# The copy of a block's sums one chunk later in ScalarE's order, in a graph aggregation with an expert layer

### Which function is being tuned?

```python
x = x + relu(concat(LN(x), adj @ LN(x)) @ gnn_weight + gnn_bias)
h = LN(x)
H = gelu(h @ W1 + b1)                          # 8192 x 512
probs = softmax(H @ Wg + bg)                   # 8 experts
e = argmax(probs)
x = x + probs[e] * (H @ Wd[e] + bd[e])         # per row, its own expert
```

### Which lines change?

On ScalarE the copy of the finished sums moves from chunk 1 to chunk 2, the normalisation from 7 to 8, the high part of the normalised rows from 10 to 11, the first two gelus from 13 to 14; behind the last block the copies of `wd` move from 1 to 2. On VectorE the residual moves from chunk 4 to 5, where the statistics already are; the scalars, row scalars and low part move by one. On TensorE the transposes of the sums, the transposes of the normalised rows and the first two hidden products move by one; the last two stay at chunk 13. Routing, gate and scatter stay, and so do the pieces of stage two that the loop behind the last block places by chunk number.

```diff
--- before.py
+++ after.py
@@ -386,13 +386,13 @@
 
             def behind(q, s, c):
 
-                if c == 1:
+                if c == 2:
                     aggregate_copy(q, s)
-                if c == 7:
+                if c == 8:
                     block_norm(q, s)
-                if c == 10:
+                if c == 11:
                     ln_hi(q)
-                if c == 13:
+                if c == 14:
                     gelu(q, 0)
                     gelu(q, 1)
                 if c == 15:
@@ -556,17 +556,16 @@
                 nc.vector.tensor_copy(rows[:, s, :, D + 1], nm[:, 0, :])
 
             def behind(q, s, c, xcount):
-                if c == 4:
+                if c == 5:
                     dve.wait_ge(xg_in[s], xcount)
                     residual(q, s)
-                if c == 5:
                     dve.wait_ge(x2_done, q + 1)
                     ln_stats(ln_index(q), x2_tile(s))
-                if c == 6:
+                if c == 7:
                     ln_scalars(ln_index(q))
-                if c == 7:
+                if c == 8:
                     row_scalars(q, s)
-                if c == 11:
+                if c == 12:
                     ln_lo(q, s)
 
             def route(r, s, c):
@@ -955,15 +954,15 @@
                     z_and_u(c + 2)
 
             def behind(q, s, c):
-                if c == 2:
+                if c == 3:
                     pe.wait_ge(agt_done, q + 1)
                     for t in range(BT):
                         last = nc.tensor.transpose(ps[:, TB, t * P:(t + 1) * P], turned[:, t * P:(t + 1) * P], ident)
                     last.then_inc(ag_turned, 1)
-                if c == 8:
+                if c == 9:
                     turn_norm(ln_index(q))
-                if c in (11, 13):
-                    for h in range(c - 11, c - 9):
+                if c in (12, 13):
+                    for h in range((c - 12) * 2, (c - 12) * 2 + 2):
                         pe.wait_ge(xl_done, q + 1)
                         if c == 13:
                             pe.wait_ge(gelu_done, q * KH + (h - 1))
```

### What did one profiled run look like?

One profiled execution on the slowest core, in us unless ns is written; L12 is line 12 of the kernel. 1 busy time (PEld: TensorE's weight loads), 2 busy tenths in 40 slices (PEclk: granted clock), 3 DMA queues, 4 the chain that ended last, 5 costly groups with the idle time before them and its releaser, 6 DMA issues.

```text
span 1054.4 us, 18090 instructions
## 1 busy us (share of the span) xinstructions
PE 1010.5 (96%) x5376; PEld 853.2 (81%) x5377; DVE 852.2 (81%) x1434; ACT 765.0 (73%) x1029; POOL 375.1 (36%) x446
## 2 busy tenths in 40 slices
PE   5999999999999999999999999999999998999994
PEld 4777788888888888888888888888888886899994
DVE  4787878787878787878787878888888887898884
ACT  6787787777777777777777767777767675677773
POOL 5772104141414141414141414141323234755554
PEclk9999999999999999999999999999999997999997
DMA  8666999999988989898989998989899974222220
GB/s 310 238 206 244 338 352 327 335 336 329 339 332 336 334 330 339 331 339 333 338 328 336 331 342 329 339 331 336 335 330 341 335 300 132 58 85 71 72 63 20
DMA packets 58960, 294.74 MB, mean 280 GB/s; under 512 B 8857, under 2 KB 19484, under 8 KB 26032
## 3 DMA queue, kind: packets, MB, share of 16 engines
q1 hardware_dynamic: 54432, 285.76, 74.0%
q0 software_dynamic: 4352, 8.53, 2.3%
q10 hardware_dynamic: 144, 0.07, 0.0%
HBM read 285.19 MB, written 9.65 MB: 280 GB/s over the span
## 4 chain that ended last, share of the span: by engine, by line
PE 80%; POOL 7%; DVE 6%; issue 3%; ACT 2%; DMA 2%; POOLq 0%; SPq 0%; DVEq 0%; ACTq 0%
PE ps L908 23%; PE ps L910 22%; PE ps L909 22%; PE ps L983 4%; PE ps L1044 3%; DVE lo L468 3%; ACT hi L321 2%; POOL ms L834 1%; POOL rs L846 1%; PE ps L1045 1%; DVE st L475 1%; PE ps L926 1%; POOL md L835 1%; POOL buckets L859 1%; PE ps L1046 1%
## 5 line engine op out<-in xcount | busy, mean ns | idle before, releaser
L468 DVE TENSOR_TENSOR lo<-raw,hi 128x1024 fp32r<-128x1024 f32 x512 | 610.9, 1222 | 104.1 <-ACT hi L321 90.9
L321 ACT CAST hi<-raw 128x1024 fp32r<-128x1024 f32 x512 | 532.4, 1053 | 175.0 <-PE ps L910 172.8
L908 PE MATMUL ps<-hi,zh 128*128 128x512 f32 x1024 | 411.4, 402 | 11.9 <-DVE lo L468 11.9
L910 PE MATMUL ps<-hi,zl 128*128 128x512 f32 x1024 | 400.3, 391 | 0.0
L909 PE MATMUL ps<-lo,zh 128*128 128x512 f32 x1024 | 399.4, 390 | 0.0
L908 PEld LDWEIGHTS ps<-hi,zh 128*128 128x128 f32 x1024 | 192.4, 188 | 60.5 <-issue 12.7
L910 PEld LDWEIGHTS ps<-hi,zl 128*128 128x128 f32 x1024 | 192.2, 188 | 42.5
L909 PEld LDWEIGHTS ps<-lo,zh 128*128 128x128 f32 x1024 | 192.7, 188 | 37.0
L859 POOL DMA_INDIRECT buckets<-rows,slot x64 | 69.1, 1080 | 202.2 <-DVE slot L618 186.3
L834 POOL TENSOR_TENSOR ms<-st 128x4 f32<-128x4 f32 x32 | 20.0, 625 | 322.5 <-DVE st L475 318.9
L850 POOL TENSOR_TENSOR ex<-cst,df 128x32 f32<-128x32 f32 x16 | 99.7, 6231 | 82.4 <-DVE df L585 82.4
(11 more groups left out here) (113 smaller groups left out, 907.1 us busy)
## 6 DMA issues: line engine op xcount, KB each, us to landing
raw<-in_adj SPq DMA_DIRECT2D x256, 1024.0 KB, 5.3
xg<-in_x SPq DMA_DIRECT2D x32, 256.0 KB, 4.8
rows<-buckets SPq DMA_DIRECT2D x72, 66.0 KB
wdraw<-in_wd SPq DMA_DIRECT2D x1, 2048.0 KB, 7.9
out<-o,ids POOLq DMA_INDIRECT x72
buckets<-rows,slot POOLq DMA_INDIRECT x64, 4.9
buckets<-padrows SPq DMA_DIRECT2D x9, 66.0 KB
bdb<-in_bd SPq DMA_DIRECT2D x1, 512.0 KB, 3.7
```

Of the source, the lines that this page charges most:

```text
L321: act.copy(hi[:, j % HL, :], raw[:, c % RAW, h, :]).then_inc(hi_done, 1)
L468: nc.vector.tensor_tensor(lo[:, j % HL, :], raw[:, c % RAW, h, :], hi[:, j % HL, :].bitcast(F32), ALU.subtract).then_inc(lo_done, 1)
L908: nc.tensor.matmul(dst, ah, bh, start=start, stop=False)
L910: return nc.tensor.matmul(dst, al, bh, start=False, stop=stop)
```

### What were the times without the change?

| | |
|---|---|
| time, median of 3 | 1057.93 us |
| the profiled execution's own span | 1054.4 us |
| TensorE matmul (PE) busy | 1010.5 us, 96% |
| VectorE (DVE) busy | 852.2 us, 81% |
| ScalarE (ACT) busy | 765.0 us, 73% |
| GpSimd (POOL) busy | 375.1 us, 36% |
| chain that ended last, share of PE | 80% |
| stretch of blocks 1 to 15 | about 153 to 879 us |
| between two copies of a block's sums | 51.9 us (257.20 to 309.08) |

### What was predicted before the run?

TensorE was taken to set the pace where the change acts: 1057.9 us less 6.8 at the block boundaries plus 1.9 (1.5 tail, 0.4 small new waits) gives 1053.0 us, range 1050.5 to 1057.5.

### Did it help?

Change in run time: -0.73%.

| | before | after |
|---|---|---|
| time, median of 4 runs each | 1058.22 us (1057.61 to 1058.90) | 1050.43 us (1049.32 to 1050.82) |
| the profiled execution's span | 1054.4 us | 1047.5 us |
| TensorE matmul busy | 1010.5 us, 96% | 1004.4 us, 96% |
| between two copies of a block's sums | 51.9 us | 51.3 us |
| last matmul of the sums to the first expert matmul | 24.26 us | 25.55 us |

The ratio is 0.9927, interval 0.9913 to 0.9941: 7.8 us faster by the medians. The forecast was 1053.0 us.

A forecast was written before the change was run, and what follows sets the result against it.

The forecast's parts named there:

- TensorE sets the pace, and its only waits are at the third unit: Loop, 130 to 879 us: TensorE waits only for VectorE's low halves, 14 times, 2.3 us in all.
- 0.45 us a boundary, 15 times, 6.8 us: Block boundaries: three matmuls took 1.13 us instead of 0.68; removing this loss at 15 boundaries saves 6.8 us.
- Listed idle time of 0.16 us: Block boundaries: TensorE's idle time there is 0.16 us, and the true loss is larger.
- Block 1 loses at its boundary only, like the others: Block 1: counted as one of the 15 boundaries, with 0.45 us to gain.
- 0.4 us for small new waits: Small new waits after the change, taken as a cost of 0.4 us.
- The main fear: Loop: ScalarE's moved normalisation delays a unit 0.45 us in 15 blocks; with 3 us tail cost, 1061 us; slower had 0.10.
- a slack of 0.2 us: Loop, at ScalarE's moved normalisation: 5.25 us of work and wait against four units of 5.44 us.
- 1.5 us more behind the last block: Tail: subtraction behind two splits and a normalisation, hidden product 2.1 us later, 0.6 us given back; 1.5 us taken.
- the costs of 1.9 us: Tail and small new waits together: 1.9 us added to the forecast time.

The follow-up runs named there:

- a second one: The changed kernel, unaltered, run again on another chip, where the kernel before took 1057.73 us: 1050.72 us, ratio 0.9930.

### Why was the prediction right in direction and too small?

Main cause: before, ScalarE's copy of a block's finished sums stood ahead of the high part of the new block's third unit (a unit is six matmuls, half a chunk) and had to wait for TensorE to end the old block. So TensorE ran short at the block boundaries, 0.49 us at each of 14 and about 0.3 us at the one into block 1. Moving the copy of ScalarE alone by one chunk gave the whole gain (1049.65 us against 1057.50); putting only the copy back took it away (1057.88 us, ratio 1.000), though VectorE's stops for GpSimd stayed as short as the change had made them (16.9 us against 27.4).

- *TensorE sets the pace, and its only waits are at the third unit.* Right for blocks 2 to 15: the 14 waits went to none between 130 and 872 us. Doing the copy twice at the old place made each block 0.46 us longer (1065.90 us in all); doing it twice at the new place left the block at 51.4 us. So the place made the copy's length count.
- *0.45 us a boundary, 15 times, 6.8 us.* This term was mis-sized: the loop gave 7.97 us. The block period fell from 51.86 to 51.37 us, 0.49 us. I had summed three matmuls behind the wait; TensorE stayed slightly short for some units more, about 0.5 us over the 14 boundaries. Listed idle time of 0.16 us was rightly not taken for the loss: 2.3 us of it stood for 6.9 us. The list also had the wait of the weight loads at the same places, which I passed over: 8.2 us, 0.59 a boundary, of which 0.04 us is there without any stall (a weight load lasts 0.19 us and the next begins 0.23 us after it).
- *Block 1 loses at its boundary only, like the others.* This went into the 15 times 0.45 us unexamined, as my list of waits began at 130 us. In block 1 TensorE also waited 1.93 us for low parts that VectorE held back while it waited for GpSimd's reciprocal root. With the scalars a chunk later that was 1.01 us, and the whole of block 1 gained 1.07 us where 0.45 was put down; with the copy alone moved it gained 0.55 us. So about 0.5 us goes with the chain moved behind the copy, by one execution of each kernel.
- *0.4 us for small new waits.* TensorE had none between 130 and 872 us. The main fear was that the normalisation on ScalarE, at its new place, would delay the unit behind it, with a slack of 0.2 us, and make it 1061 us. The slack held: in block 4 the high part behind the normalisation began at 278.32 us and its low part was done at 280.62 us, 0.4 us ahead of the matmul that needs it, and it was 0.4 us in all of blocks 2 to 15. ScalarE's instructions overlap by about 0.1 us each, which the count had left out.
- *1.5 us more behind the last block.* Right mechanism, somewhat less. The hidden product began 1.81 us later (2.1 estimated), because VectorE's subtraction came 1.83 us after its input was ready, behind splits of the expert weights. The counting matmuls and a transpose ran ahead of it and gave back 0.52 us (0.6), so 1.29 us up to the first expert matmul. With the old order there the kernel took 1049.60 us against 1050.72, 1.1 us less.

The failed step is the size of the terms in the sum, not the mechanism. The loop's 6.8 us were 7.97, short by 1.2 us, about half of it in block 1 and half at the boundaries; the costs of 1.9 us were 1.0 in the profiles (1.29 less the 0.3 us that stage two happened to be shorter). So 4.9 us were forecast where the traces hold 6.9 us, as the spans have it (1054.4 to 1047.5). The first comparison gave 7.8 us by medians and a second one 7.0 us, so up to 0.8 us of the miss is the spread of the runs. The range was cut too close on the fast side: every one of its small terms had been taken as a cost.

What stays open: how much of the tail's 1.8 us comes from the splits and how much from the short normalisations, both ahead of the subtraction, was not tried apart; nor was it tried what would remove the wait that block 1 still has.

### What carries over to other kernels?

An instruction that must wait for another engine to drain belongs behind all the work that its own engine can still do ahead: where slots limit the run-ahead, as here, a good place is right behind the piece that takes the last slot, since that piece waits for the same event anyhow (places further back were not tried). Move that one instruction alone first; the consumers here didn't have to move (1049.65 us without them), and the code behind the loop, where nothing hides a chain, was better left in its old order here (1.1 us). When a repeated stall of TensorE looks small in the idle time of its matmuls, read the wait of its weight loads beside it (8.2 us against 2.3, for a loss of 6.9), compare the starts across it or the period of a block, and look at the first pass of the loop on its own.

### What did the runs show of the hardware?

- A matmul that starts after a short wait delays the next too: 0.34 us to the next start (311.93 to 312.27, and 314.83 to 315.17 with the copy doubled), where the steady spacing is 0.227 us. The loss of 0.49 us a block is made of 0.32 us at the late start (0.55 less 0.227), 0.11 us at the next and 0.06 us over the unit and the one behind it; the listed idle time is only 0.16 us, because it counts from the end of the matmul before, which lasts 0.39 us.
- Two ScalarE copies of 0.57 us back to back start 0.47 us apart, an overlap of 0.10 us. The Trainium skill, "ScalarE: Activation LUTs", section What ACT_TABLE_LOAD costs, states an overlap of about 93 ns for activations back to back; the trace agrees. What an added instruction costs is its start-to-start time, 0.46 us a block here, not its duration.
- Behind the last block TensorE's granted clock is 1.00 of full speed between 872 and 875 us after the change, 0.50 between 878 and 890, and 1.00 again from 890.5 us. It fell inside a wait of TensorE that lasted 4.72 us (875.49 to 880.21 us), behind 32 gate matmuls of 8 columns. The 512-column matmuls stood 0.43 us apart there (885.12 to 889.38 us) against 0.227 in the loop: the level of 1.2 GHz. In the kernel before, these matmuls ran at 0.50 too (890.63 to 896.24 us). The Trainium skill, "TensorE: Matmul & The Clock Gate", section Wait — 56ns, not 53.3ns?, gives 426.7 ns at that level, and the trace agrees; at 2.4 GHz it gives 215.7 ns, where these matmuls show 227, so there the trace differs by 11 ns.
